# The D skip of an SSM layer: folded into the weights instead of scaled and transposed for each tile

**Profile.** One profiled execution on the slowest core, in us unless ns is written; L12 is line 12 of the kernel. 1 busy time (PEld: TensorE's weight loads), 2 busy tenths in 40 slices (PEclk: granted clock), 3 DMA queues, 4 the chain that ended last, 5 costly groups with the idle time before them and its releaser, 6 DMA issues.

```text
span 291.4 us, 7373 instructions
## 1 busy us (share of the span) xinstructions
PE 256.9 (88%) x2155; PEld 220.8 (76%) x2158; DVE 219.8 (75%) x619; ACT 144.7 (50%) x492; POOL 214.5 (74%) x291
## 2 busy tenths in 40 slices
PE   2999959589999999999999999999999999999400
PEld 1858836487898899889878988998898789889200
DVE  4688996566868868795978688687959786886256
ACT  2765986626554545735355545457353555452000
POOL 8668997718888888887888888878988885647200
PEclk9999997959999999999999999999999999999955
DMA  5721906974879977977788788789778887850094
GB/s 152 230 74 43 330 2 177 300 217 128 243 220 257 280 240 220 284 231 232 238 269 239 229 237 296 230 247 273 217 221 263 269 258 210 251 170 20 28 298 125
DMA packets 68855, 61.55 MB, mean 211 GB/s; under 512 B 6608, under 2 KB 52304, under 8 KB 68816
## 3 DMA queue, kind: packets, MB, share of 16 engines
q1 hardware_dynamic: 66256, 55.83, 63.9%
q0 software_dynamic: 2560, 5.25, 6.3%
HBM read 56.27 MB, written 4.78 MB: 210 GB/s over the span
## 4 chain that ended last, share of the span: by engine, by line
PE 75%; DVE 11%; ACT 4%; POOL 3%; DMA 3%; issue 3%; SPq 1%; POOLq 0%; DVEq 0%; ACTq 0%
PE bank L854 20%; PE bank L895 10%; PE bank L849 5%; PE bank L797 5%; PE bank L789 4%; PE bank L813 3%; PE bank L781 3%; PE bank L891 3%; PE bank L763 3%; PE bank L777 3%; PE bank L768 2%; PE bank L831 2%; DMA decay<-res_dram 2%; DVE acc L1435 2%; PE bank L840 2%
## 5 line engine op out<-in xcount | busy, mean ns | idle before, releaser
L854 PE MATMUL bank<-blkT,w_up 128*128 128x128 f32 x512 | 65.2, 281 | 3.6 <-ACT xrow L1063 1.9
L854 PEld LDWEIGHTS bank<-blkT,w_up 128*128 128x128 f32 x512 | 61.1, 194 | 6.9 <-issue 4.6
L617 POOL DMA_INDIRECT res_dram<-xrow,sidx x40 | 40.7, 1017 | 16.8 <-DVE xrow L1376 12.5
L569 POOL DMA_INDIRECT blk<-xn_dram,gidx x40 | 45.6, 1141 | 8.7 <-issue 7.3
L1063 ACT ACTIVATE xrow<-bank 128x512 f32<-128x512 f32 x40 | 25.2, 631 | 29.1 <-PE bank L854 26.2
L895 PE MATMUL bank<-w,xrow 128*128 128x128 f32 x256 | 35.5, 283 | 0.3 <-DVE xrow L1363 0.3
L895 PEld LDWEIGHTS bank<-w,xrow 128*128 128x128 f32 x256 | 32.0, 196 | 1.6 <-issue 1.6
L1348 DVE TENSOR_TENSOR xrow<-xrow,bank 128x512 f32<-128x512 f32 x40 | 27.3, 683 | 7.7 <-PE bank L854 5.2
L1280 DVE SCALAR_TENSOR_TENSOR kq<-sd,rms,bias_kq 128x512 f32<-128x512 f32 x32 | 23.3, 766 | 9.6 <-POOL rms L584 9.0
L610 POOL TENSOR_TENSOR rstd<-mv,mhalf 128x1 f32<-128x1 f32 x40 | 27.4, 686 | 0.4
L602 POOL TENSOR_TENSOR qs<-kqT,e_row 128x512 f32<-128x512 f32 x16 | 20.5, 1281 | 6.9 <-ACT kqT L1028 6.5
(11 more groups left out here) (240 smaller groups left out, 627.9 us busy)
## 6 DMA issues: line engine op xcount, KB each, us to landing
w_up<-in_L_ffn_W_dram SPq DMA_DIRECT2D x96, 256.0 KB
w<-in_L_ffn_W_dram SPq DMA_DIRECT2D x48, 256.0 KB, 3.9
e_row<-e_dram SPq DMA_DIRECT2D x16, 256.0 KB, 4.2
decay<-l_dram SPq DMA_DIRECT2D x4, 512.0 KB, 5.3
gam<-in_L_ffn_gamma_dram SPq DMA_DIRECT2D x32, 64.0 KB
shift_y<-in_L_ffn_beta_dram SPq DMA_DIRECT2D x32, 64.0 KB
decay<-res_dram SPq DMA_DIRECT2D x4, 320.0 KB, 4.4
acc<-in_L_attn_u_dram SPq DMA_DIRECT2D x4, 256.0 KB, 3.8
```

The source lines that it names most:

```text
L569: g.indirect_dma_start(out=blk[:, b % SLOTS, :], out_offset=None, in_=xn_dram, in_offset=bass.IndirectOffsetOnAxis(ap=gidx[:, entry(b):ent ...
L617: g.indirect_dma_start(out=res_dram, in_=res[:, b % HALF, :], in_offset=None, out_offset=bass.IndirectOffsetOnAxis(ap=sidx[:, entry(b):ent ...
L854: last = m(bank[out][:, c * P:(c + 1) * P], w_up[:, u % SETS, n, c * P:(c + 1) * P], blkT[:, b % 2, :], start=True, stop=True)
```

**Old kernel.**

| | before |
|---|---|
| median of 3 runs | 293.11 us (290.74 to 293.56) |
| profiled execution: its own time | 293.11 us |
| profiled execution: span | 291.4 us |
| TensorE matmul busy | 256.9 us (88%) |
| VectorE busy | 219.8 us (75%) |
| GpSimd busy | 214.5 us (74%) |
| ScalarE busy | 144.7 us (50%) |
| mean granted TensorE clock | 0.957 |

**Computes.**

```python
xn = _layernorm(x)                                   # 2048 rows of 128
z, x, Bg, Cg, ... = split(xn @ W_in)                 # x: 4 heads of 64
theta = cumsum(angles * dt)                          # angles of the rotation
K = _rope(Bn + B_bias, theta); Q = _rope(Cn + C_bias, theta)   # cos and sin of theta
y = y_intra + y_inter
y = y + D[None, None, :, None] * x                   # the D skip
y = y * silu(z)
out = y.reshape(b, L, 256) @ W_out
```

**Change tried.** The product of D and x is no longer made for each tile. GpSimd makes `w_skip` once, in the first stage: the x columns of W_in, each scaled by the D of its head. TensorE then computes the transposed D skip of a tile as a product of `w_skip` and the transposed normed rows `xnT`, in two float32 matmuls of 128x128x128 where two float32 transposes stood. The absolute value of theta moves from ScalarE to VectorE, as one instruction at the start of each iteration.

```diff
+            pool.wait_ge(rest_in, 16 * RESTS)
+            g.tensor_tensor(w_skip[:, :].rearrange("p (h d) -> p h d", d=HD),
+                            w_in[:, DI:2 * DI].rearrange("p (h d) -> p h d", d=HD), bc(dskip[:, :], HD, 1), ALU.mult)\
+                .then_inc(skip_ready, 1)
...
             def project_x(t):
                 again(pe, s["x_ready"], t)
                 again(pe, s["xs_ready"], t)
-                again(pe, s["xd_ready"], t)
...
             def inter(u):
                 again(pe, s["acc_done"], u)
-                pe.wait_ge(s["xd_ready"], u + 1)
+                pe.wait_ge(skip_ready, 1)
                 for c in range(2):
-                    m(bank[3][:, c * P:(c + 1) * P], x_d[:, u % 2, 2 * c:2 * c + 2, :].rearrange("p h d -> p (h d)"),
-                      ident[:, :], is_transpose=True, start=(c == 0), stop=False)
+                    m(bank[3][:, c * P:(c + 1) * P], w_skip[:, c * P:(c + 1) * P], xnT[:, u * P:(u + 1) * P],
+                      start=(c == 0), stop=False)
...
             def sines(t):
-                act.wait_ge(theta_ready, t // TB + 1)
-                a(ang[:, :], theta[:, t, :], ACT.Abs).then_inc(s["ang_ready"], 1)
+                act.wait_ge(s["ang_ready"], t + 1)
...
                 a(trig[:, 0, :, :].rearrange("p h n -> p (h n)"), theta[:, t, :], ACT.Sin, scale=TWO_PI)
-                act.wait_ge(s["ang_ready"], t + 1)
...
             def gates(t):
                 a(tile, tile, ACT.Silu).then_inc(s["gate_ready"], 1)
-                again(act, s["inter_psum"], t - 1)
-                for h in range(NH):
-                    last = a(x_d[:, t % 2, h, :], bank[0][:, h * HD:(h + 1) * HD], ACT.Copy, scale=dskip[:, h:h + 1])
-                last.then_inc(s["xd_ready"], 1)
+                act.wait_ge(s["x_psum"], t + 1)
...
+            def token(t):
+                again(dve, s["trig_ready"], t)
+                th = theta[:, t, :]
+                stt(ang[:, :], th, -1.0, th, ALU.mult, ALU.max).then_inc(s["ang_ready"], 1)
...
             diagonal(0)
+            token(0)
...
+                if first and t > 0:
+                    token(t)
                 if b0 is not None:
                     norm_y(b0 - 2)
```

More of the change, by code:

```diff
@@ L137, in build @@
         qs = sb("qs", [P, NH * P])
-        x_d = sb("x_d", [P, 2, NH, HD])
+        w_skip = sb("w_skip", [P, DI])
         state = sb("state", [P, NH, HD])
@@ L277, in build @@
             "z_psum", "z_ready", "turns_cut", "lg_read", "tot_psum"))
-        g_ready, lng_ready, wstate_ready, lnw_ready, rows_cut, arm_psum, decay_ready, own_ready, decay_done = (
-            sem(n) for n in ("g_ready", "lng_ready", "wstate_ready", "lnw_ready", "rows_cut", "arm_psum", "decay_ready", "own_ready",
+        g_ready, lng_ready, wstate_ready, lnw_ready, rows_cut, arm_psum, skip_ready, decay_ready, own_ready, decay_done = (
+            sem(n) for n in ("g_ready", "lng_ready", "wstate_ready", "lnw_ready", "rows_cut", "arm_psum", "skip_ready", "decay_ready", "own_ready",
                              "decay_done"))
         names = ("x_psum bc_psum sq_done ms_ready rms_ready k0_ready q0_ready ang_ready"
-                 " trig_ready xd_ready rot_dve rot_pool k_rot kT_psum qT_psum kT_ready qT_ready"
+                 " trig_ready rot_dve rot_pool k_rot kT_psum qT_psum kT_ready qT_ready"
                  " score_psum sd_ready x_ready xs_ready gate_ready qs_ready inter_psum intra_psum state_psum bcw_ready"
```

**Effect.** The kernel now needs 0.66% more time.

| | before | after |
|---|---|---|
| median of 20 runs | 292.78 us (290.74 to 293.75) | 294.89 us (292.31 to 296.15) |
| profiled execution: its own time | 293.11 us | 295.18 us |
| profiled execution: span | 291.4 us | 293.4 us |
| TensorE matmul busy | 256.9 us | 258.2 us |
| VectorE busy | 219.8 us | 230.5 us |

The ratio is 1.0066, with a 95% interval of 1.0044 to 1.009: the changed kernel is 1.9 us slower (1.3 to 2.6 us). The forecast was 295.1 us.

A forecast was written before the change was run, and what follows sets the result against it. The prediction took TensorE to set the loop's pace: 3.5 us of added matmul instructions less up to 1.5 us of ended waits gives 2.0 us net, so 295.1 us, range 292.5 to 297.6.

The forecast's parts named there:

- The cost of the matmuls: TensorE in the loop: two matmuls as four instructions, about 0.44 us against 0.22 us, add 3.5 us over 16 tiles.
- The part that comes back: TensorE's 0.2 us waits for VectorE's gated y in seven iterations end, giving back up to 1.5 us.
- The relief of ScalarE: ScalarE loses about a us of copies and one Abs per tile; this becomes idle time, as it waits 29.9 us for TensorE.
- The absolute value on VectorE: One more VectorE instruction per tile fits its 17.7 us wait for the squares; the sines have room ahead of the squares.
- The one product on GpSimd: First stage: the single GpSimd product falls into a wait there; no size given.
- The way to the other side: Loop start: silu wait ends a us sooner, gated y waits end, matmuls half hidden: near 291.5 us; judged unlikely.

**Why the prediction was right.**

The main cause is TensorE's instruction count. The loop is paced by TensorE, which is busy 25.8 of 26 us in the middle of the loop, before and after, and the change puts four float32 instructions of 0.11 us where two stood. That costs 0.22 us for each tile, and 0.2 us of every second tile comes back out of a wait that TensorE had before. A pair of iterations went from 26.73 to 26.98 us, eight pairs make 2.0 us, and the kernel went from 292.78 to 294.89 us (ratio 1.0066, 1.0044 to 1.009).

- **The cost of the matmuls.** The prediction took 0.11 us for an instruction from an expert matmul and 0.22 us for the two transposes, and so 0.22 us more for each tile, 3.5 us in all. The four new instructions take 0.45 us in the chain of waits, where the two transposes took 0.22 us. A further matmul of this size in each tile took 0.22 us and lengthened a pair by 0.45 us. With the matmuls turned back into two transposes, and all else of the change kept, the time was that of before (ratio 0.9992, 0.996 to 1.0025). The Trainium skill, FP8 and Floating Point Precision, section TensorE Precision Notes, says that true float32 takes four passes through the array. The trace fits: 0.22 us at the full clock of 2.4 GHz (granted 1.00 from 66 to 90 us) are 530 cycles, a little over four for each of 128 columns.
- **The part that comes back.** The prediction said that TensorE's seven waits of 0.2 us for VectorE's gated y, 1.5 us in all, would vanish, as VectorE's work before them starts from a projection ahead of the added matmuls. They did vanish, also where the D skip alone was changed and the absolute value stayed on ScalarE. VectorE's product for the gated y started 9.73 us after the projection of x before and 9.74 us after it in the changed kernel, so only TensorE came later. The waits came back (1.5 us, seven times) where TensorE had its old instruction count, and once they were used up a second dose of the same size was paid in full, 0.45 in place of 0.25 us for a pair.
- **The relief of ScalarE is worth nothing.** The prediction said that ScalarE's saved time would become idle time. ScalarE is busy 15.3 us less (144.7 to 129.4 us), about 1.0 us in each tile, and waits that much longer. The changed kernel with its additional matmuls turned back into transposes kept this relief and had the time of before (ratio 0.9992).
- **The absolute value on VectorE is free.** The prediction said that the instruction fits into VectorE's wait for the squares and that the sines have room ahead of them. This held in its result, but the room was smaller than the prediction had it. The instruction was taken as one short piece of work; in four of 16 tiles it took 1.2 to 2.0 us, and in three of these the sines ended just as the squares could start. Moved alone, it gave a ratio of 0.9992 (0.9964 to 1.0019), and a pair stayed at 26.73 us.
- **The one product on GpSimd is free.** The prediction put it into a wait of the first stage. It takes 0.61 us, from 14.38 us on, GpSimd then still waits 1.6 us for ScalarE, and a group of TensorE's matmuls ahead of the loop starts at 43.66 us after and at 43.65 us before.
- **The way to the other side.** The prediction gave a small chance to a gain at the start, where TensorE waits 1.9 us for ScalarE's silu of the first block, and said that VectorE's product would take the gain up again. It did. The silu does come earlier, and TensorE does the next eight matmuls 0.9 us sooner (from 55.48 instead of 56.38 us). Then it waits for VectorE's product of the first block, which starts at 58.57 us after and at 58.56 us before, and goes on at 59.30 us after and at 59.29 us before. The wait for the silu is gone, but nothing is gained: the matmuls of this stretch ran at a lower granted clock (0.79 in place of 1.00 from 50 to 58 us), and the wait for VectorE's product, 1.8 us before, is 2.0 us.

**What to carry to other kernels.**

Moving work out of an engine that waits into one that sets the pace is a loss even where the work shrinks: here about 1.0 us of ScalarE's time for a tile was bought with 0.22 us of TensorE's, and the kernel became 1.9 us slower. Count TensorE's instructions, not its matmul calls: in this kernel a float32 transpose is one instruction and a float32 matmul of the same size is two. A short wait that the pacing engine has in the same iteration can pay for the first dose of added work; here it paid for no second one. So look for such waits before multiplying a cost by the number of iterations.

**What the runs showed of the hardware.**

**A VectorE instruction stretched beside one of GpSimd.** The absolute value takes 0.28 us as a rule. In four of the 16 tiles of the kernel after it took 1.2 to 2.0 us, each time beside GpSimd's product at L607. In six others the two records overlap by at most 0.06 us and it took its 0.28 us. One case of each kind from its timeline:

```profile
160.48 1.89 DVE L1260 SCALAR_TENSOR_TENSOR ang<-theta 128x128 f32<-128x128 f32 x1
160.94 1.27 POOL L607 TENSOR_TENSOR qs<-kqT,e_row 128x512 f32<-128x512 f32 x1
162.41 0.31 ACT L1014 ACTIVATE trig<-theta 128x128 f32<-128x128 f32 x1 [2.83 <-DVE ang L1260]
```

```profile
146.06 0.28 DVE L1260 SCALAR_TENSOR_TENSOR ang<-theta 128x128 f32<-128x128 f32 x1
146.28 1.29 POOL L607 TENSOR_TENSOR qs<-kqT,e_row 128x512 f32<-128x512 f32 x1
```

In the first, VectorE ends at 162.37 us, 0.16 us after GpSimd; the other three stretched ones end 0.15 to 0.16 us after it as well. The Trainium skill, SBUF — State Buffer, section Who interferes with whom, says that a VectorE instruction with two SBUF inputs contends with a GpSimd instruction that reads SBUF, and that issue order decides which of the two blocks. The trace agrees that the one is held until the other ends. On the order it is not clear: by the recorded starts VectorE was 0.46 to 0.59 us ahead in three of the four stretched cases, time enough for its 0.28 us, and still was held, while with 0.22 us ahead it was not. GpSimd's recorded times are rough, so which of the two really started first stays open. No run took GpSimd's product away, so that it is the cause rests on the common end alone.

**The start of the loop differs between traces by more than the change is worth.** Six kernels were traced, before, after and the four variants between and beyond them. The traces agree within 0.12 us up to one group of matmuls that starts at 43.65 to 43.77 us, and then differ in TensorE's granted clock. At 59.29 to 59.45 us they meet again, where TensorE goes on after VectorE's product of the first block; what remains arises behind that point. Busy time by window (start and end, length; busy us of PE, PEld, DVE, ACT and POOL with their instructions; granted clock; DMA share and GB/s), 58 to 66 us, first before, then after, then the changed kernel with two transposes:

```profile
58.00:66.00 8.00, 6.71 (x35) 6.68 (x36) 4.85 (x12) 2.16 (x6) 1.32 (x3) 0.57 0.78 216
```

```profile
58.00:66.00 8.00, 6.70 (x41) 6.25 (x43) 4.97 (x13) 2.50 (x7) 2.34 (x4) 0.79 0.88 239
```

```profile
58.00:66.00 8.00, 6.67 (x54) 5.47 (x54) 5.55 (x16) 4.01 (x15) 3.64 (x6) 1.00 0.98 287
```

The granted clock is 0.57, 0.79 and 1.00 there (1.2 GHz for part of the window in the first two), after waits of TensorE of 1.8, 2.0 and 1.4 us that ended at 59.3 us, and the second tile's projection starts at 65.72, 64.66 and 63.04 us. It does not follow the change: with the whole change and a third matmul it starts at 65.89 us, as late as before. The profiled execution with two transposes had a span of 288.7 us, the lowest of all, while its median of 12 runs, 292.23 us, is that of the kernel before beside it, 292.17 us. One trace of each kernel would have made it 2.7 us faster. The distance between iterations does not have that error, and a median over runs has less of it.

**One wait stays unexplained.** In the trace of the kernel after, ScalarE started a copy 0.9 us late once, and TensorE waited for it:

```profile
118.78 0.60 ACT L1029 ACTIVATE kqT<-bank 128x512 f32<-128x512 f32 x1 [0.92 <-PE bank L785]
...
119.52 0.68 PE L834 MATMUL bank<-w_out,yT 128*128 128x128 f32 x4 [0.69 <-ACT kqT L1029]
```

None of the other five traces has it, and the pair of iterations that holds it took 27.91 in place of 26.98 us. Its cause stays open.
